# Expert lists of a mixture-of-experts stage: a one-hot over 128 places, the half carried by the moving operand, and rows normalised before they are stored

## The chip, the cores and the metric

The kernel runs on one core of a Trainium2 chip. The metric is device time in microseconds (us). TensorE (PE in the profile) does matrix products, VectorE (DVE) and ScalarE (ACT) elementwise work, GpSimd (POOL) elementwise work and the indirect transfers, SyncE (SP) issues the other transfers. Each engine runs its own instructions in order and waits for others on semaphores. Tensors lie in SBUF with 128 partitions; matrix products end in eight PSUM banks.

## The reference, cut to what matters

Three residual blocks work on 2048 tokens of 256 channels: a cross attention with a pooled context, a self attention over 32 tokens with 16 heads, and a feed-forward block with 8 experts. The change lies in the last one:

```python
xn = x_flat * jax.lax.rsqrt(jnp.mean(x_flat * x_flat, axis=-1, keepdims=True) + EPS) * norm_weight
logits = xn @ router_w.T + router_b
probs = jax.nn.softmax(logits, axis=-1)
gates, idx = jax.lax.top_k(probs.T, cap)          # cap = 2048 / 8 = 256 tokens for each expert
xe = xn[idx]
hmid = jnp.einsum('ech,efh->ecf', xe, fc1_w) + fc1_b[:, None, :]
hmid = jax.nn.gelu(hmid, approximate=False)
ye = jnp.einsum('ecf,ehf->ech', hmid, fc2_w) + fc2_b[:, None, :]
weighted = (ye * gates[..., None]).reshape(-1, h)
out = jnp.zeros((T, h), x.dtype).at[flat_idx].add(weighted)
gate_sums = jnp.zeros((T, 1), x.dtype).at[flat_idx].add(gates.reshape(-1, 1))
out = out / jnp.maximum(gate_sums, 1e-09)
```

x_flat here is the layer-normalised x, so the normalisation of a row is one scale and one shift for each token. Each expert takes the 256 tokens with the highest probability for it, and its output is added to the residual x.

## The kernel before, in words

**Ahead of the experts.** Tokens lie as 16 tiles of 128. After the attention the residual x (tile `RES`) is stored tile by tile, by SP, to the output and a second time to a scratch tensor `x2` in HBM. VectorE computes the rows' scale (`rr`) and shift (`shift`), the probabilities, and finds each expert's 256th highest value in 15 rounds of counting (L1168, with a small product on TensorE in each round). `place_t` is then the place, from 1 to 256, of every chosen token in its expert's list, and 0 for the others. Three numbers that sum up to the gate, scale and shift in bf16 each are kept in `facts` (11 values a token and expert: tile, token, 3 gate parts, 3 scale parts, 3 shift parts); GpSimd makes the scale and shift parts (`parts`, L593), ScalarE and GpSimd in turn the gate parts (L838 to L841 and L633).

**A list.** For expert e VectorE compares a ramp of 256 places with the places of 16 x 128 tokens (`onehot`, L1222): 128 x 4096 bf16. TensorE multiplies, for each of the 16 tiles and each of the two halves of 128 places, the one-hot (stationary) with 11 facts (moving) (`make_list`, L1558): 32 products into bank 7. VectorE (`listed`, L1241 to L1257) reads the token indices (`IDX`) and three sums (`WS`: gate, scale, shift) from it.

**Rows.** GpSimd gathers the 256 rows with two indirect transfers (`gather`, L642) from `x2` into `XE`, ScalarE scales and shifts them (`normed_rows`, L825), TensorE transposes them (`expert_turn`, L1588), and VectorE writes them out as a rounded part and its rest (`expert_rows`, L1269 to L1272).

**An expert on each engine.** The loop is unrolled by two. TensorE does, for expert e: `up(e)` (L1603, 32 products of 256 columns with the first weights and the rest passes), the list of expert e + 2, the transposes of expert e + 1, and `down(e)` (L1611, 48 products). ScalarE does `pick` (a copy of one expert's facts), the rows of e + 1, GELU and a rounded copy (L812, L817), and the rounded copies of the next weights (`split`, `split_down`). VectorE does the one-hot of e + 2, the rests of the hidden values (L1280), `listed`, `expert_rows(e + 1)` and `rows_out(e)` (L1292, L1294: bias, then gate). GpSimd does, in this order: `gather(e + 2)`, `up_rest(e + 2)` (L615), the first half of `down_rest(e + 1)` (L623), the two transfers of `scatter(e)` (L653, an indirect transfer that adds to the output), and the second half of `down_rest(e + 1)`. The second half of `down(e + 1)` on TensorE waits for that last one (`w2l_ready`), the scatter waits for VectorE's L1294, and the one-hot is behind L1294 on VectorE.

Of the kernel before, what the change touches and what calls it, by code (L numbers as in the profile page):

```python
# [42 lines left out]
NV = 11  # L43
# [3 lines left out]
def constants():  # L47
# [24 lines left out]
        ("ramp", np.broadcast_to(np.arange(1, CAP + 1), (P, CAP))),  # L72
# [5 lines left out]
        ("token", np.stack([np.broadcast_to(np.arange(NT), (P, NT)), np.broadcast_to(p[:, None], (P, NT))], -1).reshape(P, -1)),  # L78
# [12 lines left out]
def perceiver(nc, a, out):  # L91
# [8 lines left out]
    with ExitStack() as ctx:  # L100
# [121 lines left out]
        POS = reuse(NT * NE // 2, "X").bitcast(BF16).rearrange("p (e t) -> p e t", t=NT)  # L222
# [5 lines left out]
        facts_e = sb("facts_e", [P, NT, NV], BF16)  # L228
        ramp = sb("ramp", [P, CAP, NT], BF16)
        w_ot = ramp[:, :, :].rearrange("p c t -> p (c t)").bitcast(F32)[:, 0:DC * D].rearrange("p (c d) -> p c d", c=DC)  # L230
        OH = reuse(NT * CAP // 2, "RES").bitcast(BF16).rearrange("p (c t) -> p c t", t=NT)
# [12 lines left out]
        WS = sb("WS", [P, NE, CH, 3])  # L244
        WT = sb("WT", [P, CH])
# [121 lines left out]
        picked = sem("picked")  # L367
# [3 lines left out]
        index_step = sem("index_step")  # L371
        list_done = sem("list_done")
        idx_ready = sem("idx_ready")
        list_step = sem("list_step")
# [23 lines left out]
        x2_dram = nc.dram_tensor("x2", (TOK, D), F32).ap()  # L398
        x2_tiles = x2_dram.rearrange("(t p) d -> p t d", p=P)
# [26 lines left out]
        def indices_of(e):  # L426

            return e + CH
# [6 lines left out]
        def _(sp):  # L435
# [53 lines left out]
        def _(pool):  # L489
# [103 lines left out]
            def parts(v, x, left, count):  # L593

                for k in range(3):
                    nc.gpsimd.tensor_copy(facts[:, :, :, v + k], x).then_inc(split_step, 1)
                    pool.wait_ge(split_step, count + 2 * k + 1)
                    if k < 2:
                        nc.gpsimd.tensor_tensor(left, x, facts[:, :, :, v + k], ALU.subtract).then_inc(split_step, 1)
                        pool.wait_ge(split_step, count + 2 * k + 2)  # L600
                    x = left


            pool.wait_ge(norm_facts, 1)
            for v in range(2):
                nc.gpsimd.tensor_copy(facts[:, :, :, v], bf16c("token").rearrange("p (t v) -> p t v", v=2)[:, :, v].unsqueeze(2).broadcast_to([P, NT, NE]))
# [1104 lines left out]
```

## Time and profile before

| | |
|---|---|
| three runs | 363.76, 366.3 and 366.67 us, median 366.3 us |
| the profiled execution | 367.48 us, of which the span from first to last instruction is 365.6 us |
| busy in the span | PE 275.3 us (75%), DVE 253.6 us (69%), POOL 219.0 us (60%), ACT 156.5 us (43%) |
| chain of work that ended last | PE 41%, DVE 32%, issue 10%, DMA 6%, ACT 5%, POOL 3% |

The span has three stages: up to about 188 us the two attention blocks, from there to about 238 us the router and the choice of the tokens, then the eight experts. Busy shares are means over stages with different limits, so the stage of the experts is read by itself in the rows below. A row of the timeline says when an instruction began, how long it took, and in brackets how long its engine was idle before it and what ended that.

### The profile page before, as it was taken

How to read it: one execution, taken by the hardware profiler on the slowest of the kernel's cores; microseconds unless marked ns; L12 is line 12 of the kernel's file. 1: busy time of each engine (PE TensorE's matmuls, PEld its weight loads, DVE VectorE, ACT ScalarE, POOL GpSimd, SP SyncE). 2: the span in 40 equal slices, each digit the busy share in tenths (PEclk: the TensorE clock that was granted, in tenths of full speed). 3: DMA queues.
4: the chain of work that ended last, by engine and by line, in shares of the span. 5: the costliest groups of instructions: out<-in, count | busy, mean ns of one | idle time of the engine just before them, and what ended most of it. 6: DMA issues, size and time to landing. Idle time of an engine off the chain costs nothing.

```text
span 365.6 us, 9605 instructions
## 1 busy us (share of the span) xinstructions
PE 275.3 (75%) x3557; PEld 228.8 (63%) x3573; DVE 253.6 (69%) x683; ACT 156.5 (43%) x364; POOL 219.0 (60%) x202
## 2 busy tenths in 40 slices
PE   1977938966999999895821112799999999999891
PEld 0655736754776767673510001699999898998891
DVE  3895683598799999998357777644855838564530
ACT  2177706232444535342114000365856657573750
POOL 5659723542466667573109930236889898898653
PEclk9998966985799999998555555579999989999998
DMA  8990000350011101011035130114274566726222
GB/s 253 377 382 27 0 0 1 130 219 2 30 61 34 57 29 57 32 47 45 30 113 175 57 115 0 30 31 144 31 260 71 218 151 165 258 34 200 28 30 29
DMA packets 24930, 36.14 MB, mean 99 GB/s; under 512 B 2112, under 2 KB 19520, under 8 KB 24768
## 3 DMA queue, kind: packets, MB, share of 16 engines
q1 hardware_dynamic: 21824, 31.49, 24.9%
q0 software_dynamic: 3072, 4.20, 6.8%
q8 instruction: 22, 0.36, 0.4%
q14 instruction: 12, 0.10, 0.1%
HBM read 29.39 MB, written 6.29 MB: 98 GB/s over the span
## 4 chain that ended last, share of the span: by engine, by line
PE 41%; DVE 32%; issue 10%; DMA 6%; ACT 5%; POOL 3%; DVEq 1%; SPq 1%; ACTq 0%; POOLq 0%
PE bank L1611 10%; PE bank L1603 8%; PE bank L1446 5%; DMA RES<-x,IDX 4%; PE bank L1485 4%; DVE CTX L1168 4%; DVE X L1084 3%; PE bank L1558 3%; PE bank L1354 2%; DVE X L1063 2%; PE bank L1364 2%; DVE X L1073 2%; DVE mx L1069 2%; PE bank L1475 2%; DVE X L1059 2%
## 5 line engine op out<-in xcount | busy, mean ns | idle before, releaser
L623 POOL TENSOR_TENSOR W2l<-V,W2h 128x1024 fp32r<-128x1024 f32 x16 | 42.1, 2632 | 2.1 <-ACT W2h L806 2.1
L570 POOL TENSOR_TENSOR X<-X,cf 128x512 f32<-128x512 f32 x16 | 16.6, 1040 | 42.8 <-DVE X L1063 35.0
L653 POOL DMA_INDIRECT out<-CTX,IDX x16 | 32.7, 2044 | 12.7 <-DVE CTX L1294 10.6
L1603 PE MATMUL bank<-XETf,CTX 128*128 128x256 f32 x128 | 39.7, 392 | 0.0
L1611 PE MATMUL bank<-W2h,rounded 128*128 128x256 f32 x128 | 37.6, 294 | 2.1 <-DVE HMl L1280 1.8
L1603 PE MATMUL bank<-rounded,W1h 128*128 128x256 f32 x128 | 38.7, 384 | 0.0
L1611 PE MATMUL bank<-W2l,rounded 128*128 128x256 f32 x128 | 36.7, 287 | 0.0
L1611 PE MATMUL bank<-W2h,HMl 128*128 128x256 f32 x128 | 36.7, 286 | 0.0
L1485 PE MATMUL bank<-w_o,AT 128*128 128x264 f32 x64 | 26.4, 503 | 11.5 <-DVE X L1088 6.9
L1280 DVE TENSOR_TENSOR HMl<-bank,rounded 128x512 fp32r<-128x512 f32 x32 | 22.0, 690 | 17.9 <-ACT rounded L817 17.3
L1446 PE MATMUL bank<-rounded,XTh 128*128 128x512 f32 (+1 forms) x128 | 32.8, 383 | 0.8 <-issue 0.8
L748 ACT ACTIVATE X<-X 128x512 f32<-128x512 f32 x16 | 10.1, 632 | 51.4 <-DVE X L1073 51.4
L642 POOL DMA_INDIRECT RES<-x,IDX x16 | 16.8, 1052 | 18.1 <-PE bank L1588 8.1
L806 ACT ACTIVATE W2h<-V 128x1024 fp32r<-128x1024 f32 x16 | 16.8, 1058 | 25.3 <-PE bank L1611 20.1
L1603 PEld LDWEIGHTS bank<-rounded,W1h 128*128 128x128 f32 x128 | 25.1, 196 | 3.8
L812 ACT ACTIVATE bank<-bank,cols 128x256 f32<-128x256 f32 x64 | 25.8, 443 | 3.1 <-PE bank L1603 2.9
L1446 PEld LDWEIGHTS bank<-rounded,XTh 128*128 128x128 f32 x128 | 23.3, 210 | 6.0 <-issue 1.5
L1611 PEld LDWEIGHTS bank<-W2h,rounded 128*128 128x128 f32 x128 | 25.0, 195 | 2.8 <-issue 2.5
L1611 PEld LDWEIGHTS bank<-W2l,rounded 128*128 128x128 f32 x128 | 25.1, 196 | 0.0
L1292 DVE TENSOR_TENSOR RES<-bank,CTX 128x256 f32<-128x256 f32 x16 | 6.7, 419 | 26.5 <-PE bank L1611 26.5
L581 POOL TENSOR_TENSOR AT<-head_parts 128x256 f32<-128x256 f32 x16 | 14.8, 923 | 16.8 <-ACT head_parts L759 15.0
L1611 PEld LDWEIGHTS bank<-W2h,HMl 128*128 128x128 f32 x128 | 24.8, 193 | 0.0
(218 smaller groups left out, 774.8 us busy)
## 6 DMA issues: line engine op xcount, KB each, us to landing
CTX<-in_w SPq DMA_DIRECT2D x16, 512.0 KB, 6.6
V<-in_w SPq DMA_DIRECT2D x8, 1024.0 KB, 5.5
CTX<-in_ctx SPq DMA_DIRECT2D x4, 1024.0 KB, 11.9
X<-in_x SPq DMA_DIRECT2D x4, 512.0 KB, 6.5
out<-RES SPq DMA_DIRECT2D x16, 128.0 KB, 1.7
x<-RES SPq DMA_DIRECT2D x16, 128.0 KB, 1.8
CTX<-in_b SPq DMA_DIRECT2D x1, 1024.0 KB, 8.0
V<-in_w_qkv SPq DMA_DIRECT2D x1, 768.0 KB, 13.7
```

The source lines that it names most:

```text
L570: nc.gpsimd.tensor_tensor(KE[:, :, :, :], QKT[j % 2][:, 1, :, :].unsqueeze(2).broadcast_to([P, NP, 2, S]), f32c("half").unsqueeze(1).unsqu ...
L581: nc.gpsimd.tensor_tensor(AT[:, :, :].rearrange("p c q -> p (c q)"), head_parts[:, 0, :], head_parts[:, 1, :], ALU.add).then_inc(at_ready, 1)
L623: nc.gpsimd.tensor_tensor(W2l[:, f, :], W2[:, j, f, :], W2h[:, f, :].bitcast(F32), ALU.subtract).then_inc(w2l_ready, 1)
L642: nc.gpsimd.indirect_dma_start(XE[:, j, h, :], None, x2_dram[:, :], bass.IndirectOffsetOnAxis(ap=IDX[:, e, h:h + 1], axis=0)).then_inc(s_x ...
L653: nc.gpsimd.indirect_dma_start(out[:, :], bass.IndirectOffsetOnAxis(ap=IDX[:, e, h:h + 1], axis=0), Y[:, j, h, :], None, compute_op=ALU.ad ...
L806: nc.scalar.activation(W2h[:, f, :], W2[:, j, f, :], ACT.Copy).then_inc(w2h_ready, 1)
L812: nc.scalar.activation(bank[k][:, f * CAP:(f + 1) * CAP], bank[k][:, f * CAP:(f + 1) * CAP], ACT.Gelu, bias=cols[:, bass.ds(e * FC + (col_ ...
L1280: nc.vector.tensor_tensor(HMl[:, 2 * k:2 * k + 2, :], bank[k][:, :].rearrange("p (f s) -> p f s", f=2), HMh[:, 2 * k:2 * k + 2, :].bitcast ...
L1446: last = nc.tensor.matmul(to, x[:, c, :], w[:, c, part], start=k == 0, stop=k == len(passes) - 1)
L1485: last = nc.tensor.matmul(bank[7][:, 0:D + NE], AT[:, c, :], w_o[:, c, :], start=c == 0, stop=c == DC - 1)
L1603: last = nc.tensor.matmul(bank[f // 2][:, (f % 2) * CAP:(f % 2 + 1) * CAP], w[:, f * P:(f + 1) * P], x, start=k == 0, stop=k == len(passes ...
L1611: last = nc.tensor.matmul(bank[4 + h][:, 0:D], x[:, f, h * P:(h + 1) * P], w[:, f, :], start=f == 0 and k == 0, stop=f == FC - 1 and k == ...
```

## The change

The one-hot now runs over 128 places: `LOW` holds the place within its half, and `HIGH` a 1 for the half that a token is in. `in_half` multiplies an expert's facts with both columns of `HIGH`, so that the moving operand of the list has 2 x 5 columns and 16 products make both halves. The scale and shift leave the facts (5 values in place of 11): ScalarE normalises all 16 tiles of `RES` in place after they have gone to the output, SP stores them in four pieces to `normed_rows`, and the gather reads from there. The tile number in the facts is now held as tile times 128, so that an index is one addition.

```diff
-NV = 11
+NV = 5
...
         def indices_of(e):
-            return e + CH
+            return CH * (e + 1)
...
                 sp.dma_start(out_dram[:, t, :], RES[:, t, 0:D]).then_inc(s_res, 16)
-                sp.dma_start(x2_tiles[:, t, :], RES[:, t, 0:D]).then_inc(s_rows, 16)
             sp.wait_ge(wl_ready, DC)
             for j in range(2):
                 down_weights(j, j)
+            for q in range(4):
+                sp.wait_ge(rows_ready, (q + 1) * QT)
+                sp.dma_start(rows_tiles[:, q * QT:(q + 1) * QT, :], RES[:, q * QT:(q + 1) * QT, 0:D]).then_inc(s_rows, 16)
...
-            for k, x in enumerate((rr[:, NT:], shift[:, :])):
-                parts(5 + 3 * k, x.unsqueeze(2).broadcast_to([P, NT, NE]), rest[:, :, :], 5 * k)
...
-            pool.wait_ge(s_rows, 16 * NT)
+            pool.wait_ge(s_rows, 16 * 4)
...
             nc.scalar.activation(prob[:, :, :], logit[:, :, :], ACT.Exp).then_inc(exp_out, 1)
 
+            act.wait_ge(norm_facts, 1)
+            act.wait_ge(s_res, 16 * NT)
+            for t in range(NT):
+                nc.scalar.activation(RES[:, t, 0:D], RES[:, t, 0:D], ACT.Identity, bias=shift[:, t:t + 1], scale=rr[:, NT + t:NT + t + 1]).then_inc(rows_ready, 1)
...
             def expert(e, j, i):
                 for k in range(FB):
-                    if k == (0 if later(e, 1) else FB // 2):
-                        normed_rows(e + 1, 1 - j, i + j)
                     hidden(e, k)
...
+            then(nc.vector.reciprocal(gsum[:, :], gsum[:, :]))
             dve.wait_ge(place_turned, 1)
-            counted(nc.vector.tensor_copy(POS[:, :, :], bank[6][:, 0:P].rearrange("p (t e) -> p e t", e=NE)))
-            then(nc.vector.reciprocal(gsum[:, :], gsum[:, :]))
+            slot_of = bank[6][:, 0:P].rearrange("p (t e) -> p e t", e=NE)
+            then(nc.vector.tensor_scalar(HIGH[:, 1, :, :], slot_of, float(P), None, ALU.is_gt))
+            counted(nc.vector.scalar_tensor_tensor(LOW[:, :, :], HIGH[:, 1, :, :], -float(P), slot_of, ALU.mult, ALU.add))
+            then(nc.vector.tensor_scalar(HIGH[:, 0, :, :], slot_of, float(P), None, ALU.is_le))
             nc.vector.tensor_tensor(gate[:, :, :], gate[:, :, :], over_experts(gsum), ALU.mult).then_inc(gate_ready, 1)
...
+            def slots_low(e):
+                return nc.vector.tensor_tensor(OH[:, :, :], ramp[:, :, :], LOW[:, bass.ds(e, 1), :].broadcast_to([P, P, NT]), ALU.is_equal)
+
+            def in_half(to, e, n):
+                return nc.vector.tensor_tensor(to, facts[:, :, bass.ds(e, 1), 0:n].broadcast_to([P, NT, CH, n]),
+                                               HIGH[:, :, bass.ds(e, 1), :].rearrange("p h e t -> p t h e").broadcast_to([P, NT, CH, n]), ALU.mult)
 
             def onehot(e):
                 dve.wait_ge(list_done, e)
-                nc.vector.tensor_tensor(OH[:, :, :], ramp[:, :, :], POS[:, bass.ds(e, 1), :].broadcast_to([P, CAP, NT]),
-                                        ALU.is_equal).then_inc(onehot_ready, 1)
+                slots_low(e)
+                in_half(facts_e[:, :, :, :], e, NV).then_inc(onehot_ready, 1)
...
-            def listed(to, of, h):
+            def listed(to, of):
                 for t in range(NT):
-                    last = nc.tensor.matmul(to, OH[:, h * P:(h + 1) * P, t], of[:, t, :], start=t == 0, stop=t == NT - 1)
+                    last = nc.tensor.matmul(to, OH[:, :, t], of[:, t, :, :].rearrange("p h v -> p (h v)"), start=t == 0, stop=t == NT - 1)
                 return last
...
                 for h in range(CH):
-                    pe.wait_ge(rows_ready, CH * e + h + 1)
+                    pe.wait_ge(s_xe[j][h], 16 * (i + 1))
```

Three places show how the instructions move. First VectorE in the step of one expert, from the one-hot of e + 2 to the last rest of the hidden values of e; before:

```order
L1222 TENSOR_TENSOR RES<-ramp,X 128x4096
L1280 TENSOR_TENSOR HMl<-bank,rounded 128x512 x3
L1247 COPY WT<-bank 128x2
L1248 COPY WS<-bank 128x6
L1251 SCALAR_TENSOR_TENSOR IDX<-bank,WT 128x2
L1254 TENSOR_TENSOR WS<-WS,bank 128x6
L1256 TENSOR_TENSOR WS<-WS,bank 128x6
L1280 TENSOR_TENSOR HMl<-bank,rounded 128x512
```

and with the change (its own line numbers; the one-hot lies in `RES`):

```order
L1199 TENSOR_TENSOR RES<-ramp,X 128x2048
L1203 TENSOR_TENSOR facts_e<-X 128x160
L1249 TENSOR_TENSOR HMl<-bank,rounded 128x512 x3
L1224 TENSOR_SCALAR IDX<-bank 128x1 x2
L1225 TENSOR_REDUCE WS<-bank 128x2
L1249 TENSOR_TENSOR HMl<-bank,rounded 128x512
```

The one-hot is half as wide and is followed by a second instruction, the product of the facts with the halves.

Second, ScalarE from the exponential of the router (the first row) to the first expert; before:

```order
L789 ACTIVATE X<-X 128x128
L797 ACTIVATE W1h<-CTX 128x1024 x2
L806 ACTIVATE W2h<-V 128x1024 x2
L838 ACTIVATE X<-X 128x128
L841 ACTIVATE X<-X 128x128 x2
L825 ACTIVATE RES<-RES,WS 128x256 x2
L830 ACTIVATE facts_e<-X 128x176
L812 ACT_TABLE_LOAD
```

and with the change:

```order
L776 ACTIVATE X<-X 128x128
L781 ACTIVATE RES<-RES,shift,rr 128x256 x16
L789 ACTIVATE W1h<-CTX 128x1024 x2
L798 ACTIVATE W2h<-V 128x1024 x2
L817 ACTIVATE X<-X 128x128
L820 ACTIVATE X<-X 128x128 x2
L804 ACT_TABLE_LOAD
```

The sixteen row tiles stand ahead of the first weights' copies, and the gathered rows and the pick are gone, here and in every expert.

Third, TensorE's first lists, up to the list of expert 1, before and then with the change:

```order
L1558 MATMUL bank<-X,RES 128x2 x32
L1558 MATMUL bank<-X,RES 128x11 x32
L1588 MATMUL bank<-cf,RES 128x128 x4
L1558 MATMUL bank<-X,RES 128x11 x32
```

```order
L1527 MATMUL bank<-facts_i,RES 128x4 x16
L1527 MATMUL bank<-facts_e,RES 128x10 x16
L1547 MATMUL bank<-cf,RES 128x128 x4
L1527 MATMUL bank<-facts_e,RES 128x10 x16
```

Every list has 16 products in place of 32, here and in the experts.

## Rows read from the trace of the kernel before

**Rows 1.** Windows of experts 3 and 4: length, busy us of PE, PEld, DVE, ACT, POOL, clock, DMA share, GB/s.
```profile
283.70:300.68 16.98, 16.10 (x127) 15.48 (x126) 11.04 (x17) 9.74 (x18) 15.22 (x8) 0.90 0.58 168
300.68:315.70 15.02, 14.63 (x127) 14.00 (x126) 10.22 (x17) 9.71 (x18) 13.26 (x8) 1.00 0.64 191
```
**Rows 2.** The chain that ended last, experts 0, 1, 3 and 7: start, us, what.
```profile
238.19 8.72 PE bank L1603 x40
246.91 1.99 PE bank L1558 x32
249.39 5.66 PE bank L1611 x48
255.05 6.26 PE bank L1603 x40
293.65 7.20 PE bank L1611 x48
345.16 6.28 PE bank L1603 x40
```
**Rows 3.** Timeline of POOL: start, us, engine line op, out<-in, [idle before <-what ended it].
```profile
280.73 1.01 POOL L642 DMA_INDIRECT RES<-x,IDX  x1 [0.17 <-issue]
285.39 2.36 POOL L623 TENSOR_TENSOR W2l<-V,W2h 128x1024 fp32r<-128x1024 f32 x1
288.71 3.73 POOL L653 DMA_INDIRECT out<-CTX,IDX  x1 [0.97 <-DVE CTX L1294]
292.75 1.57 POOL L653 DMA_INDIRECT out<-CTX,IDX  x1 [0.30 <-issue]
296.89 1.01 POOL L642 DMA_INDIRECT RES<-x,IDX  x1 [0.16 <-issue]
...
304.88 1.63 POOL L653 DMA_INDIRECT out<-CTX,IDX  x1 [0.97 <-DVE CTX L1294]
306.81 2.02 POOL L653 DMA_INDIRECT out<-CTX,IDX  x1 [0.30 <-issue]
311.42 1.01 POOL L642 DMA_INDIRECT RES<-x,IDX  x1 [0.16 <-issue]
```
**Rows 4.** Timeline of DVE beside it.
```profile
284.02 0.42 DVE L1292 TENSOR_TENSOR RES<-bank,CTX 128x256 f32<-128x256 f32 x1 [3.47 <-PE bank L1611]
284.60 3.31 DVE L1294 TENSOR_SCALAR CTX<-RES,WS 128x256 f32<-128x256 f32 x1 [0.15 <-DVE RES L1292]
288.66 2.28 DVE L1222 TENSOR_TENSOR RES<-ramp,X 128x4096 bf16<-128x4096 bf16 x1
...
305.08 2.29 DVE L1222 TENSOR_TENSOR RES<-ramp,X 128x4096 bf16<-128x4096 bf16 x1 [0.17 <-issue]
```
**Rows 5.** The halved one-hot of the first list: duration ns min/median/max, starts, shapes.
```profile
L1228 DVE TENSOR_TENSOR RES<-ramp,X x2: 1217/1380/1542, 226.9 to 228.0; 128x2048 bf16<-128x2048 bf16 x2
```
**Rows 6.** Timeline from the gates to the first expert, all engines.
```profile
226.64 0.29 DVE L1216 TENSOR_TENSOR X<-X,gsum 128x128 f32<-128x128 f32 x1
...
230.77 1.16 POOL L642 DMA_INDIRECT RES<-x,IDX  x1 [0.81 <-POOL X L633]
...
234.94 0.60 ACT L825 ACTIVATE RES<-RES,WS 128x256 f32<-128x256 f32 x1 [0.57 <-DMA RES<-x,IDX]
...
236.08 2.11 PE L1558 MATMUL bank<-X,RES 128*128 128x11 bf16 x32
...
237.12 0.47 DVE L1272 SCALAR_TENSOR_TENSOR rounded<-bank,cols,rounded 128x256 fp32r<-128x256 f32 x1
```
**Rows 7.** Timelines of ACT and POOL while VectorE counts.
```profile
193.04 0.31 ACT L789 ACTIVATE X<-X 128x128 f32<-128x128 f32 x1 [8.84 <-DVE X L1154]
209.45 3.60 POOL L629 COPY ramp<-cb 128x4096 bf16<-128x4096 bf16 x1
```
**Rows 8.** Timelines of POOL and PE at the end of expert 6.
```profile
338.63 2.95 POOL L623 TENSOR_TENSOR W2l<-V,W2h 128x1024 fp32r<-128x1024 f32 x1
339.27 0.36 PE L1611 MATMUL bank<-W2h,rounded 128*128 128x256 f32 x1 [1.83 <-DVE HMl L1280]
```

More of the change, by code:

```diff
@@ L591, in _ @@
             attention_steps(pool, step)
[L593 to L601, printed above, removed]
             pool.wait_ge(norm_facts, 1)
             for v in range(2):
-                nc.gpsimd.tensor_copy(facts[:, :, :, v], bf16c("token").rearrange("p (t v) -> p t v", v=2)[:, :, v].unsqueeze(2).broadcast_to([P, NT, NE]))
-            for k, x in enumerate((rr[:, NT:], shift[:, :])):
-                parts(5 + 3 * k, x.unsqueeze(2).broadcast_to([P, NT, NE]), rest[:, :, :], 5 * k)
+                nc.gpsimd.tensor_copy(facts[:, :, :, v], bf16c("token").rearrange("p (t v) -> p t v", v=2)[:, :, v].unsqueeze(2).broadcast_to([P, NT, NE])).then_inc(split_step, 1)
             def up_rest(e, j):
@@ L817, in hidden @@
                 nc.scalar.activation(HMh[:, 2 * k:2 * k + 2, :], bank[k][:, :].rearrange("p (f s) -> p f s", f=2), ACT.Copy).then_inc(hmh_ready, 1)
-            def normed_rows(e, j, i):
-                act.wait_ge(ws_ready, e + 1)
-                for h in range(CH):
-                    act.wait_ge(s_xe[j][h], 16 * (i + 1))
-                    scale, bias = (WS[:, bass.ds(e, 1), h, k:k + 1].rearrange("p e k -> p (e k)") for k in (1, 2))
-                    nc.scalar.activation(XE[:, j, h, :], XE[:, j, h, :], ACT.Identity, bias=bias, scale=scale).then_inc(rows_ready, 1)
-            def pick(e):
-                act.wait_ge(list_done, e)
-                nc.scalar.activation(facts_e[:, :, :], facts[:, :, bass.ds(e, 1), :].rearrange("p t e v -> p t (e v)"), ACT.Copy).then_inc(picked, 1)
             for j in range(2):
@@ L854, in _ @@
             for j in range(2):
-                pick(j + 2)
                 expert(j, j, 0)
@@ L858, in _ @@
                 for j in range(2):
-                    pick(2 * i + (j + 2))
                     expert(2 * i + j, j, i)
@@ L1225, in first_onehot @@
-            def first_onehot(h):
-                half = slice(h * P, (h + 1) * P)
-                nc.vector.tensor_tensor(OH[:, half, :], ramp[:, half, :], POS[:, 0:1, :].broadcast_to([P, P, NT]),
-                                        ALU.is_equal).then_inc(onehot_ready, 1)
-            def first_index(h):
-                dve.wait_ge(index_done, h + 1)
-                tile, within = (bank[4 + h][:, v:v + 1] for v in range(2))
-                nc.vector.tensor_copy(WT[:, h:h + 1], within).then_inc(index_step, 1)
-                dve.wait_ge(index_step, h + 1)
-                nc.vector.scalar_tensor_tensor(IDX[:, 0, h:h + 1], tile, float(P), WT[:, h:h + 1], ALU.mult, ALU.add).then_inc(idx_ready, 1)
+                slots_low(e)
@@ L1239, in listed, with first_index @@
+                in_half(facts_e[:, :, :, :], e, NV).then_inc(onehot_ready, 1)
+            def first_index():
+                dve.wait_ge(index_done, 1)
+                for h in range(CH):
+                    nc.vector.tensor_scalar(IDX[:, 0, h:h + 1], bank[4][:, 2 * h:2 * h + 1], bank[4][:, 2 * h + 1:2 * h + 2], None, ALU.add).then_inc(idx_ready, 1)
             def listed(e):
```

84 lines of the change are left out of this document (31 added, 53 removed).

## The prediction

> **What bounds the kernel now.** I read the windows of the expert stage first. Experts 3 and 4 take 16.98 and 15.02 us; in the first of them TensorE is busy 16.10 us and GpSimd 15.22 us [rows 1]. So two engines are near their limit, and a busy share alone doesn't say which one ends last.
>
> The chain of waits tells how TensorE's expert is made up (expert 0 and 1, where nothing else is on it): list 1.99 us, transposes, down 5.66 us, up 6.26 us; from the start of a list at 246.91 to the end of the next up at 261.31 (255.05 + 6.26) that is 14.40 us without a gap [rows 2]. In expert 3 the down product took 7.20 us in place of 5.66 [rows 2]: its second half waited for the weight rest that GpSimd writes last in its turn, and the granted clock fell too (0.90 in the window [rows 1]).
>
> So I read GpSimd's own turn, from gather to gather: 280.73 to 296.89 is 16.16 us, 296.89 to 311.42 is 14.53 us [rows 3]. The difference lies in the scatter. A free one takes 1.57 us; the one at 288.71 takes 3.73 us [rows 3]. VectorE's one-hot began at 288.66, 0.05 us ahead of it, and ran until 290.94; the scatter ends at 292.44, 1.50 us later, about a whole free scatter [rows 3, 4]. At 304.88 the scatter began 0.20 us ahead of the one-hot (305.08) and took 1.63 us; the second transfer, from 306.81, met the one-hot's tail (until 307.37) and took 2.02 us, again ending 1.46 us behind it [rows 3, 4]. So a one-hot that starts first holds the scatter to its end. It starts so close to the scatter because both follow L1294, which itself ran 3.31 us because GpSimd was in its subtraction until 287.75 (285.39 + 2.36) [rows 3, 4]. Of the five turns between the gathers of experts 2 to 7, three show a held scatter, one a free first transfer, and the first only a held second one.
>
> From expert 2 on GpSimd's turn, then, is what ends last, with TensorE close behind. A shorter list on TensorE alone would be waited away.
>
> **The change, part by part, in expert time.**
>
> *Lists on TensorE.* 16 products of 10 columns in place of 32 of 11. 32 products take 1.99 us at the full clock and 2.11 us at the low one [rows 2, 6], so it is the count that costs; a list takes 1.0 us less. TensorE alone would need 13.4 us for an expert.
>
> *One-hot on VectorE.* 128x4096 takes 2.28 us [rows 4]. 128x2048 took 1.217 us when undisturbed and 1.542 us at most [rows 5]; I take 1.22. The product of facts and halves (128x160, a stride of 0 in one operand) isn't in the trace: the nearest rows are two-input instructions of 128x128 in 0.29 us and 128x256 in 0.42 us [rows 4, 6]; I take 0.32, less 0.09 of overlap. Together 1.45 us (bounds 1.4 to 1.95): what holds a scatter shrinks by 2.28 - 1.45 = **0.83 us** (0.3 to 0.9).
>
> *GpSimd's turns.* Held: 16.16 - 0.83 = 15.33 us. Free: 14.53 less the 0.45 us that the one-hot's tail cost the second transfer (2.02 against 1.57 [rows 3]), 14.08 us. The turn of expert 0 had such a tail too and saves about as much: 0.5. Both stay above TensorE's 13.4, so GpSimd leads from expert 1 or 2 on.
>
> The Trainium skill ("SBUF — State Buffer", Who interferes with whom) says that a two-input VectorE instruction keeps only GpSimd's reads waiting, and infers that generating a transfer's descriptors isn't held by it. By that the sum would lose its 0.83 us terms; the scatter of 3.73 us [rows 3] speaks against it here, and the rival "old turn" below has the case.
>
> *Up to the first expert.* Splitting the places takes two more VectorE instructions ahead of the gates (0.29 us each [rows 6], partly overlapped), so the three-part split of the gates and the gather behind it come 0.45 us later than 230.77 [rows 6]. The gathered rows go to TensorE without ScalarE's 0.60 us [rows 6]: together 0.15 us earlier. The list behind the transposes ends 1.05 us sooner, but now VectorE's rows (until 237.59 [rows 6]) end last, so up(0) starts about 0.85 us ahead of its 238.19 [rows 2]. It runs at the low clock at first (8.72 us against 6.26 [rows 2]); if the clock rises at the same instant as before, half of the lead is lost. Then comes list 2, 1.0 us shorter. In sum **1.5 us** (0.9 to 1.9) at the gather of expert 2.
>
> *Rows ahead of the store.* ScalarE gets 16 more instructions of at most 0.60 us [rows 6], 9.6 us, from 193.35 [rows 7]; the weights' copies, GpSimd's subtractions and the ramp move back by as much. Before, the ramp ended at 213.05 (209.45 + 3.60 [rows 7]); GpSimd starts earlier without the scale and shift parts, the ramp is half as long, and VectorE wants it only at 226.9 [rows 5]. The stores of 2 MB have from 203 to 230.8. Cost: 0. The cover is VectorE's counting; if the stores landed after 230.8, each microsecond more would be one on the path. On SP four issues replace sixteen, past two loads of second weights; the next weights (expert 2) follow some 3 us later, with more than 30 us until they are used. GpSimd's queue only loses instructions ahead of the lists.
>
> *ScalarE and VectorE in an expert.* ScalarE loses two row instructions and the pick, and with them its wait for the gather ahead of GELU. This shows once: in expert 6, GELU waited for the rows of expert 7, and TensorE sat 1.83 us ahead of down(6), which then had its first half behind the last weight rest at 338.63 + 2.95 = 341.58 [rows 8]. With half of 5.66 us [rows 2] after that rest, down(6) could have ended at 344.41; up(7) followed it at 345.16 [rows 2]. So **0.75 us**. VectorE's shorter `listed` is hidden by GpSimd's turn: 0. TensorE now waits for the gather itself, which lands ahead of GELU's end: 0.
>
> **The sum.** 1.5 (to the gather of expert 2) + 0.5 (turn 0) + 3 x 0.83 (held turns) + 0.45 (the free turn) + 0.75 (expert 6) = 5.7 us. Expert 7 and the end stay as they are. The profiled execution took 367.48 us, which gives 361.8; the median of the runs shown, 366.3, is 1.2 below it, so I name 366.3 - 5.7 = **360.6 us**. With the bounds of its own terms (held turns 3 x 0.3 to 0.9, start 0.9 to 1.9) this case spans 3.5 to 6.4 us of gain: 359.9 to 362.8.
>
> **Rivals.**
> - *The scatter wins.* The order of one-hot and scatter hangs on 0.05 us [rows 3, 4]. If the scatter starts first in the three held turns as well, each is 14.08 in place of 15.33: 3.75 us more, 356.8. For it: it happened at 304.88. Against it: VectorE's instructions between L1294 and the one-hot are the same in number.
> - *Old turn.* The scatter is held by something that the width of the one-hot doesn't change, or the second two-input instruction holds it as long as the half saved. Then GpSimd's turns stay 16.16 and 14.53 us and what remains is 1.5 + 0.75: 364.0. Against it: both ends at 1.50 and 1.46 us behind the one-hot [rows 3, 4].
> - *Slower: the clock rises late.* Between the gates and up(0) TensorE has half as many products in its lists. Up(0) at 8.72 us lies between 6.26 at the full clock and twice that, 12.5 [rows 2]. If the clock rose only after down(0), up(0) would cost 3.8 us more and down(0) 5.66 us more, 9.5 in all: 370.1. It decides from 5.7 us on, that is with down(0) a third at the low clock. Against it: what filled TensorE before the clock rose was mostly up(0) itself, and that is unchanged.
> - *The lists aren't halved in time.* Excluded, nearly: 16 products would have to take as long as 32.
>
> **Chances.** Forecast 0.52, the scatter wins 0.14, old turn 0.20, late clock 0.07, others 0.07. One per cent (3.7 us) is about what a measurement of this kernel can tell from no change. Below 362.6 lie most of the forecast and all of the first rival: faster 0.66; old turn and the forecast's weak end: same 0.26; late clock and half of the others: slower 0.08. The range takes in the first two rivals: 355.8 to 364.8.
>
> **What would show it.** In the changed profile: lists of 16 products in about 1.0 us; GpSimd's gathers 15.3 us apart (14.1 where the scatter starts first); a held scatter of 2.9 us that ends 1.5 us behind the end of VectorE's second instruction; the second half of down waiting for the last weight rest in experts 3 to 6; no wait of TensorE for ScalarE ahead of down(6); the sixteen row instructions over before 203 and no wait of GpSimd for the stores. The forecast is wrong if gathers lie 16 us apart, if TensorE runs without gaps at 13.4 us, or if up(0) takes more than 10 us.

## The result, and the profile after

The changed kernel takes 360.25 us (median of four runs, 359.73 to 361.28) against 365.69 us of the kernel before beside it; the ratio is **0.9873 (95% interval 0.9836 to 0.991)**, 1.3% faster. A second set of runs, made beside the last experiments, gave 358.17 against 364.85 us, 0.983 (0.9787 to 0.9872). The two intervals overlap between 0.9836 and 0.9872, a gain of 4.7 to 6.0 us. The prediction was 5.7 us and 360.6 us, inside its range of 355.8 to 364.8.

The profiled execution took 359.73 us, its span 357.9 us. First the windows of experts 3 and 4 (length, busy us of PE, PEld, DVE, ACT and POOL, clock, DMA share, GB/s), which answer to [rows 1]:

```profile
279.00:293.95 14.95, 13.89 (x109) 13.07 (x108) 9.71 (x16) 8.70 (x15) 13.20 (x8) 1.00 0.61 177
293.95:308.00 14.05, 13.62 (x109) 13.00 (x109) 9.84 (x16) 8.71 (x15) 12.30 (x8) 1.00 0.65 185
```

The experts went from 16.98 and 15.02 us to 14.95 and 14.05. The first difference is larger than what the change gives, as in the window before the granted clock was 0.90 and the down product took 7.20 us [rows 1, 2]. GpSimd's busy time fell by 2.0 and 1.0 us, although it does the same instructions in an expert. About half of that is where the windows, which begin with TensorE's up product, cut GpSimd's subtractions; the other half was waiting inside the scatter. How, the timelines of DVE and POOL around the scatter of expert 2 show (start, us, engine, line, operation, in brackets the idle time before it and what ended it; L1199 is the one-hot, L1203 the product with the halves, L640 the scatter, L629 the gather, L610 the rest of the second weights). They answer to [rows 3, 4]:

```profile
279.71 3.24 DVE L1263 TENSOR_SCALAR CTX<-RES,WS 128x256 f32<-128x256 f32 x1
...
283.43 0.35 DVE L1263 TENSOR_SCALAR CTX<-RES,WS 128x256 f32<-128x256 f32 x1 [0.15 <-DVE RES L1261]
283.70 1.22 DVE L1199 TENSOR_TENSOR RES<-ramp,X 128x2048 bf16<-128x2048 bf16 x1
283.75 2.67 POOL L640 DMA_INDIRECT out<-CTX,IDX  x1 [0.95 <-DVE CTX L1263]
284.84 0.32 DVE L1203 TENSOR_TENSOR facts_e<-X 128x160 bf16 x1
...
286.72 1.57 POOL L640 DMA_INDIRECT out<-CTX,IDX  x1 [0.31 <-issue]
287.76 2.94 POOL L610 TENSOR_TENSOR W2l<-V,W2h 128x1024 fp32r<-128x1024 f32 x1
...
290.87 1.01 POOL L629 DMA_INDIRECT RES<-normed_rows,IDX  x1 [0.16 <-issue]
```

The one-hot still begins 0.05 us ahead of the scatter, but it ends at 284.92, and the scatter ends 1.50 us behind that, at 286.42, as it did before. It takes 2.67 in place of 3.73 us. The second instruction, until 285.16, doesn't move that end. What the change leaves is the first row: the gate's product takes 3.24 us in place of 0.35, as it lasts until GpSimd's subtractions are over, and GpSimd then sits idle for 0.95 us ahead of the scatter.

The chain of waits (start, us, what) shows the other side:

```profile
236.17 8.83 PE bank L1562 x40
245.00 1.01 PE bank L1527 x16
246.50 5.65 PE bank L1570 x48
...
287.76 2.95 POOL W2l L610
290.83 3.12 PE bank L1570 x24
...
331.58 2.41 POOL W2l L610
334.04 3.12 PE bank L1570 x24
337.16 6.31 PE bank L1562 x40
```

A list of 16 products takes 1.01 us. The second half of the down product (x24) waits for the last weight rest in experts 3, 5 and 6: GpSimd's turn ends last there, not TensorE.

**Where the time came from.** The stages ahead of the router vary between executions of any of these kernels: the exponential of the router began between 189.88 and 193.95 us in the fourteen traces of this study, and the granted clock between 80 and 120 us went with it (0.88 to 0.91 in the five earliest, 0.79 or 0.80 in the five latest). So I count from the exponential on, in three parts: to GpSimd's first gather of expert 2, from there to that of expert 7, and on to the end of the span.

| us | to gather 2 | gather 2 to 7 | to the end | sum |
|---|---|---|---|---|
| before, two traces | 57.04, 57.00 | 77.58, 77.60 | 37.94, 37.55 | 172.56, 172.15 |
| after, two traces | 54.77, 54.81 | 72.93, 73.00 | 37.80, 37.84 | 165.50, 165.65 |
| gain | 2.2 | 4.6 | 0 | 6.8 |

The five turns between the gathers went from 14.46, 16.19, 16.16, 14.53 and 16.24 us to 13.49, 15.10, 15.11, 14.09 and 15.14.

### The profile page after: what moved, and what is told of

Its sections match the earlier page's. It is cut to its first block, busy times and chain, and to the rows that moved or that the text cites. A ratio compares the mean times of both kernels' runs of the same rounds, so it can differ in the third digit from the quotient of the medians.

```text
span 357.9 us, 9240 instructions
## 1 busy us (share of the span) xinstructions
PE 266.9 (75%) x3429; PEld 217.2 (61%) x3429; DVE 245.8 (69%) x675; ACT 155.8 (44%) x358; POOL 206.2 (58%) x192
## 4 chain that ended last, share of the span: by engine, by line
PE 41%; DVE 34%; issue 11%; POOL 4%; ACT 3%; DMA 2%; DVEq 1%; SPq 1%; POOLq 0%; ACTq 0%
PE bank L1570 10%; PE bank L1562 8%; PE bank L1415 5%; PE bank L1454 4%; DVE CTX L1142 4%; PE bank L1323 3%; DVE CTX L1263 3%; DVE X L1058 3%; POOL W2l L610 2%; DVE X L1037 2%; PE bank L1333 2%; DVE X L1047 2%; DVE mx L1043 2%; PE bank L1444 2%; DVE X L1033 2%
## 5 line engine op out<-in xcount | busy, mean ns | idle before, releaser
L610 POOL TENSOR_TENSOR W2l<-V,W2h 128x1024 fp32r<-128x1024 f32 x16 | 42.0, 2629 | 0.0
L570 POOL TENSOR_TENSOR X<-X,cf 128x512 f32<-128x512 f32 x16 | 16.6, 1039 | 41.7 <-DVE X L1037 37.6
L640 POOL DMA_INDIRECT out<-CTX,IDX x16 | 28.5, 1780 | 14.6 <-DVE CTX L1263 12.4
L1570 PE MATMUL bank<-W2l,rounded 128*128 128x256 f32 x128 | 35.9, 280 | 0.0
L1570 PE MATMUL bank<-W2h,HMl 128*128 128x256 f32 x128 | 35.8, 280 | 0.0
L1249 DVE TENSOR_TENSOR HMl<-bank,rounded 128x512 fp32r<-128x512 f32 x32 | 21.2, 686 | 13.1 <-ACT rounded L809 12.3
L1570 PEld LDWEIGHTS bank<-W2h,rounded 128*128 128x128 f32 x128 | 24.1, 188 | 4.7 <-issue 2.5
L629 POOL DMA_INDIRECT RES<-normed_rows,IDX x16 | 16.8, 1051 | 15.5 <-PE bank L1547 7.1
L602 POOL TENSOR_TENSOR W1l<-CTX,W1h 128x1024 fp32r<-128x1024 f32 x8 | 19.0, 2381 | 9.6 <-ACT W1h L789 9.4
L1323 PE MATMUL bank<-w_in,HT 128*128 128x256 f32 x64 | 21.5, 469 | 3.7 <-ACT HT L676 2.4
```

The lines of the kernel that those rows point to most:

```text
L602: nc.gpsimd.tensor_tensor(W1l[:, j, :], W1[:, j, 0, :], W1h[:, j, :].bitcast(F32), ALU.subtract).then_inc(w1l_ready, 1)
L610: nc.gpsimd.tensor_tensor(W2l[:, f, :], W2[:, j, f, :], W2h[:, f, :].bitcast(F32), ALU.subtract).then_inc(w2l_ready, 1)
L629: nc.gpsimd.indirect_dma_start(XE[:, j, h, :], None, rows_dram[:, :], bass.IndirectOffsetOnAxis(ap=IDX[:, e, h:h + 1], axis=0)).then_inc(s ...
L640: nc.gpsimd.indirect_dma_start(out[:, :], bass.IndirectOffsetOnAxis(ap=IDX[:, e, h:h + 1], axis=0), Y[:, j, h, :], None, compute_op=ALU.ad ...
L1249: nc.vector.tensor_tensor(HMl[:, 2 * k:2 * k + 2, :], bank[k][:, :].rearrange("p (f s) -> p f s", f=2), HMh[:, 2 * k:2 * k + 2, :].bitcast ...
L1323: last = nc.tensor.matmul(bank[2 + n % 2][:, 0:D], HT[:, n % 2, c, :], w_in[:, c, :], start=c == 0, stop=c == DC - 1)
```

## The experiments

Each ran beside the kernel before; ratios are to it, with a 95% interval. Except where the text says so, only work was added or moved. The theory behind the prediction is that a comparison running on VectorE holds the scatter, and that GpSimd's turn ends last; the rivals are that the shorter lists, or the rows, are the gain.

**The one-hot made twice**

```diff
                 dve.wait_ge(list_done, e)
+                if later(e, 2):
+                    nc.vector.tensor_tensor(OH2[:, :, :], ramp[:, :, :], LOW[:, bass.ds(e, 1), :].broadcast_to([P, P, NT]), ALU.is_equal)
                 slots_low(e)
```

> The changed kernel with one more one-hot of 128x2048 (into a spare tile) ahead of the one-hot of experts 2 to 7, so that VectorE compares for about 2.4 us as it did before the change. Theory A (GpSimd's turn ends last, and the comparison holds the scatter to its end): the held scatters go back from 2.6 to about 3.8 us, the three held turns from 15.1 to about 16.3 us, the free turn and turn 0 get their tail back (0.45 and 0.5): about +4.3 us, 364.5 us. Theory B (what the change saved is TensorE's lists and the way to the first expert; the width of the comparison doesn't matter): turns stay at 15.1 and 14.1 us, at most +1 us, 360.3 to 361.3 us. It tells the one-hot's part apart from the lists'.

Measured: 360.81 us, 0.9866 (0.981 to 0.9921), the changed kernel's ratio. VectorE and GpSimd:

```profile
286.04 1.22 DVE L1211 TENSOR_TENSOR OH<-ramp,X 128x2048 bf16<-128x2048 bf16 x1
286.09 2.67 POOL L641 DMA_INDIRECT out<-CTX,IDX  x1 [0.95 <-DVE CTX L1266]
287.18 1.22 DVE L1200 TENSOR_TENSOR RES<-ramp,X 128x2048 bf16<-128x2048 bf16 x1
...
289.06 1.57 POOL L641 DMA_INDIRECT out<-CTX,IDX  x1 [0.30 <-issue]
```

The scatter ended at 288.76, 1.50 us behind the end of the **first** comparison (287.26), and the second one (287.18 to 288.40) ran beside it. So my theory A missed: it isn't the time that VectorE spends on comparing. The reading left is that the scatter waits for the one instruction that runs when it begins, and that the next one doesn't hold it. The free turn and turn 0 did get longer (14.64 and 14.15 us): from gather 2 to gather 7 it is 74.13 us, 1.2 more than in the changed kernel.

**One wide instruction again.** The test of that reading: the same 1.1 us more on VectorE, but in one instruction.

```diff
-        ramp = sb("ramp", [P, P, NT], BF16)
+        ramp = sb("ramp", [P, CAP, NT], BF16)
...
-                return nc.vector.tensor_tensor(OH[:, :, :], ramp[:, :, :], LOW[:, bass.ds(e, 1), :].broadcast_to([P, P, NT]), ALU.is_equal)
+                n = CAP if later(e, 2) else P
+                return nc.vector.tensor_tensor(OH[:, 0:n, :], ramp[:, 0:n, :], LOW[:, bass.ds(e, 1), :].broadcast_to([P, n, NT]), ALU.is_equal)
```

> The changed kernel with the one-hot of experts 2 to 7 over 256 places in one instruction again (128x4096; the lists use the first 128, so the outputs are the same). Doubling it in two instructions cost next to nothing and the scatter ended 1.49 us behind the first of the two. Theory A (a scatter is held by the one VectorE instruction that runs when it begins, to the end of that instruction, so the length of a single comparison counts): the held scatters take 3.7 us, the held turns 16.2 us, the others get the tail of 0.5 us: about +4 us against the changed kernel, 364.3 us, ratio to before 0.997. Theory B (the width doesn't count, the gain came from the lists and the start): at most +1 us, 361 us, ratio 0.990.

Measured: 363.48 us, 0.9942 (0.9907 to 0.9977). Held scatters take 3.67, 3.73 and 3.74 us again and the held turns 16.14, 16.18 and 16.24 us; from gather 2 to gather 7 it is 77.17 us against 73.0. Theory A holds for the turns; the time came out 0.8 us better than it said.

**The one-hot split, in the kernel before**

```diff
-                nc.vector.tensor_tensor(OH[:, :, :], ramp[:, :, :], POS[:, bass.ds(e, 1), :].broadcast_to([P, CAP, NT]),
-                                        ALU.is_equal).then_inc(onehot_ready, 1)
+                for h in range(CH):
+                    half = slice(h * P, (h + 1) * P)
+                    last = nc.vector.tensor_tensor(OH[:, half, :], ramp[:, half, :], POS[:, bass.ds(e, 1), :].broadcast_to([P, P, NT]), ALU.is_equal)
+                last.then_inc(onehot_ready, 1)
```

> The kernel before the change with each one-hot of 128x4096 in the experts made by two instructions of 128x2048; nothing else is changed, TensorE still has 32 products. Theory A (the single instruction holds the scatter): held scatters end 1.5 us behind the first half, they take 2.6 in place of 3.7 us and the held turns 15.1 in place of 16.2 us, three times 1.06 us: 3.2 us less than before, 361.3 to 362.5 us, ratio 0.991. Theory B (the scatter waits until VectorE has done with the one-hot as a whole, or the split isn't what counts): no difference, ratio 0.998 to 1.002.

Measured: 361.71 us, **0.9906 (0.9875 to 0.9938)**, on theory A's number. The timeline of both engines (the two halves stand in one row, x2):

```profile
284.17 2.35 DVE L1224 TENSOR_TENSOR RES<-ramp,X 128x2048 bf16<-128x2048 bf16 x2
284.22 2.66 POOL L653 DMA_INDIRECT out<-CTX,IDX  x1 [0.97 <-DVE CTX L1296]
```

VectorE does as much as before and for as long, and the scatter takes 2.66 in place of 3.73 us. From gather 2 to gather 7 it is 74.71 us: two instructions in place of one give 2.9 of the 4.6 us that the whole change gives there. (The other 0.6 us of this trace lie ahead of gather 2, where up(0) took 8.02 us in place of 8.72.)

**And split once more, in the changed kernel**

```diff
-                slots_low(e)
+                if later(e, 2):
+                    for q in (slice(0, P // 2), slice(P // 2, P)):
+                        nc.vector.tensor_tensor(OH[:, q, :], ramp[:, q, :], LOW[:, bass.ds(e, 1), :].broadcast_to([P, P // 2, NT]), ALU.is_equal)
+                else:
+                    slots_low(e)
```

> The changed kernel with each one-hot of experts 2 to 7 in two instructions of 128x1024. Theory A (the single instruction holds): 0.65 us each, held scatters of 2.05 in place of 2.65 us, held turns of 14.5 us, 3 x 0.6 us less than the changed kernel: ratio 0.982. Theory B (below some length the scatter's own start decides, or TensorE's 13.4 us and its wait for the last weight rest take over): the same as the changed kernel, ratio 0.987.

Measured: **355.99 us, 0.9767 (0.9735 to 0.9798)**; the changed kernel beside it, on the same chip, 358.17.

```profile
280.73 1.28 DVE L1211 TENSOR_TENSOR RES<-ramp,X 128x1024 bf16<-128x1024 bf16 x2
280.78 2.13 POOL L640 DMA_INDIRECT out<-CTX,IDX  x1 [0.96 <-DVE CTX L1267]
```

A piece takes 0.68 us. Held scatters of 2.07 to 2.14 us, held turns of 14.60 us: 1.6 us less from gather 2 to gather 7 (71.41). This version beats both kernels.

**The scatter first**

```diff
             def expert(e, j, i):
+                hidden_rest(e, [0])
                 onehot(e + 2)
-                hidden_rest(e, range(FB - 1))
+                hidden_rest(e, range(1, FB - 1))
```

> The changed kernel with two VectorE steps in another order: the first rest of the hidden values (128x512, it waits for ScalarE) now stands ahead of the one-hot, so that the one-hot no longer follows right behind the gate's product that releases the scatter. Theory A (the scatter is held because a comparison that starts 0.1 us ahead of it runs on VectorE): all scatters take about 1.6 us, all five turns about 14.1 us, 3 x 1.05 us less than the changed kernel: about 357 us. The price is a list that is late by less than the 0.5 to 1 us that it has to spare. Theory B (the held scatter waits for something of its own, such as the transfer before it, and the comparison only ends by chance where it does): turns stay at 15.1 us, within 0.5 us of the changed kernel's 360.3 us.

Measured: 356.93 us, 0.9775 (0.973 to 0.9821): theory A.

```profile
284.89 0.68 DVE L1249 TENSOR_TENSOR HMl<-bank,rounded 128x512 fp32r<-128x512 f32 x1
284.93 1.62 POOL L640 DMA_INDIRECT out<-CTX,IDX  x1 [0.96 <-DVE CTX L1263]
285.49 1.22 DVE L1199 TENSOR_TENSOR RES<-ramp,X 128x2048 bf16<-128x2048 bf16 x1
...
286.86 1.57 POOL L640 DMA_INDIRECT out<-CTX,IDX  x1 [0.30 <-issue]
```

The scatter began 0.04 us behind the subtraction and ran free; the comparison that began 0.56 us later didn't hold it either. All five turns are 14.1 us (70.49 us from gather 2 to 7, the shortest of all). That makes turn 0 longer, by 0.6 us: its second scatter now meets the one-hot's tail (2.17 us).

**The scatter first, in the kernel before** (the same move)

```diff
             def expert(e, j, i):
+                hidden_rest(e, [0])
                 onehot(e + 2)
-                hidden_rest(e, range(FB - 1))
+                hidden_rest(e, range(1, FB - 1))
```

> The kernel before the change with the same one move alone: the first rest of the hidden values ahead of the one-hot. Theory A (the comparison of 2.28 us holds the scatter): held scatters of 3.73 us become 1.6 us or meet at most the one-hot's tail, the held turns go from 16.16 to 14.1 to 14.6 us, some 4.5 to 6 us less: 360 to 361.2 us, about what the whole change gives. If the one-hot then meets the second transfer instead, 1.5 us less of it. Theory B (the comparison isn't what holds it): no difference, 365 to 366 us.

Measured: **384.66 us, 1.0525 (1.0476 to 1.0575)**, 20 us slower, and neither theory had it. The scatters are free (1.62 us). The timelines of ACT, DVE and POOL between experts 1 and 2, and TensorE's list (L1559):

```profile
270.11 0.34 ACT L830 ACTIVATE facts_e<-X 128x176 bf16 x1
270.35 1.08 ACT L825 ACTIVATE RES<-RES,WS 128x256 f32<-128x256 f32 x2
...
271.33 0.78 ACT L812 ACTIVATE bank<-bank,cols 128x256 f32<-128x256 f32 x2
...
272.77 0.69 DVE L1280 TENSOR_TENSOR HMl<-bank,rounded 128x512 fp32r<-128x512 f32 x1 [2.01 <-ACT rounded L817]
...
273.38 5.51 DVE L1222 TENSOR_TENSOR RES<-ramp,X 128x4096 bf16<-128x4096 bf16 x1
...
273.81 2.92 POOL L623 TENSOR_TENSOR W2l<-V,W2h 128x1024 fp32r<-128x1024 f32 x1
...
279.02 2.15 PE L1559 MATMUL bank<-facts_e,RES 128*128 128x11 bf16 x32 [3.69 <-DVE RES L1222]
```

ScalarE does the pick and the rows of the next expert ahead of GELU, so the first rest of the hidden values comes 2.01 us late, and the one-hot, which used that time, now stands behind it. It then meets GpSimd's subtraction, which reads the two weights from SBUF: the one-hot ends 2.16 us behind the end of that subtraction (276.73), that is, it had hardly run when it was shut out, and takes 5.51 us. The next three turns show the same: the one-hots begin 0.55, 0.68 and 0.59 us ahead of the subtraction and end 2.16 or 2.17 us behind it. Only in turn 0 did the one-hot keep its 2.28 us. It began 0.94 us ahead there, and the subtraction took 3.62 in place of 2.92 us:

```profile
256.85 2.28 DVE L1222 TENSOR_TENSOR RES<-ramp,X 128x4096 bf16<-128x4096 bf16 x1
257.79 3.62 POOL L623 TENSOR_TENSOR W2l<-V,W2h 128x1024 fp32r<-128x1024 f32 x1
```

Between experts 1 and 2 TensorE waits 3.69 us for its list; the granted clock is 0.84 from 280 to 340 us in place of 0.91 to 1.00 (in stretches of 20 us), and from the second turn on a turn takes 20.0 to 20.5 us. With the change ScalarE has neither pick nor rows there, and the same move gains. That it is the rows ahead of GELU is read from this chain; no run took them away alone.

**The list run twice**

```diff
                 if later(e, 1):
                     pe.wait_ge(ws_ready, e)
+                if later(e, 2):
+                    listed(bank[7][:, 0:CH * NV], facts_e)
                 listed(bank[7][:, 0:CH * NV], facts_e).then_inc(list_done, 1)
```

> The changed kernel with the list of experts 2 to 7 run twice on TensorE (32 products in place of 16, the first result overwritten). Theory A (GpSimd's turn ends last in the held turns, so TensorE's second microsecond a list is waited away there): it shows only in the first turns and the free one, where TensorE has no slack: +1.0 to 1.5 us, 361.3 to 361.8 us, ratio 0.991. Theory B (the shorter list is what the change gains, 1 us an expert): +6 us, 366 us, ratio 1.003.

Measured: 361.08 us, 0.9889 (0.9855 to 0.9924): theory A. In the trace 1.0 us is lost in turn 0 (14.48 us) and 0.5 us ahead of it, where list 2 is 1.0 us longer and up(0) happened to be 0.4 us shorter (8.38 us); the other turns stay 15.12, 15.12, 14.09 and 15.17 us. TensorE is now on the chain in nearly every step, and yet no later: its slack in a held turn was about the microsecond that was added.

**The rows alone**

```diff
-                slots_low(e)
-                in_half(facts_e[:, :, :, :], e, NV).then_inc(onehot_ready, 1)
+                nc.vector.tensor_tensor(OH[:, :, :], ramp[:, :, :], LOW[:, bass.ds(e, 1), :].broadcast_to([P, CAP, NT]),
+                                        ALU.is_equal).then_inc(onehot_ready, 1)
...
-            def listed(to, of):
+            def listed(to, of, h):
                 for t in range(NT):
-                    last = nc.tensor.matmul(to, OH[:, :, t], of[:, t, :, :].rearrange("p h v -> p (h v)"), start=t == 0, stop=t == NT - 1)
+                    last = nc.tensor.matmul(to, OH[:, h * P:(h + 1) * P, t], of[:, t, :], start=t == 0, stop=t == NT - 1)
```

> One part of the change alone: rows normalised on ScalarE ahead of the store, 5 facts in place of 11, no rows on ScalarE in the experts; but the one-hot over 256 places in one instruction, 32 products a list and the copy of the facts on ScalarE as before. Theory A: GpSimd's turns stay 16.2 (three held), 14.5 and 14.5 us; what is left is 0.75 us in expert 6 and about 0.5 to 1 us ahead of the first expert: 1.3 to 1.8 us less than before, 363 to 364.4 us, ratio 0.9960. Theory B (the rows were what GELU, the list and so the scatter waited for): 3 us or more, ratio at most 0.992.

Measured: 363.48 us, 0.9964 (0.993 to 0.9998): theory A. The turns are those of before (77.59 us from gather 2 to 7), and 1.6 us are won ahead of gather 2. Up(0) begins 1.05 us sooner behind the exponential there; the other 0.55 us is up(0) itself (8.17 us), which differs from trace to trace by when the granted clock rose.

**The rows back on ScalarE**

```diff
+            def rows_copied(e, j, i):
+                act.wait_ge(ws_ready, e + 1)
+                for h in range(CH):
+                    act.wait_ge(s_xe[j][h], 16 * (i + 1))
+                    nc.scalar.activation(XE[:, j, h, :], XE[:, j, h, :], ACT.Copy).then_inc(xe_copied, 1)
...
                 for k in range(FB):
+                    if k == (0 if later(e, 1) else FB // 2):
+                        rows_copied(e + 1, 1 - j, i + j)
                     hidden(e, k)
```

> The changed kernel, but ScalarE copies the gathered rows in place ahead of GELU, where it scaled them before the change, and TensorE waits for that copy. Theory A (the rows on ScalarE cost little while GpSimd's turn ends last, and show at the first expert and in expert 6): 0.5 us at the first expert and 0.75 us in expert 6, +1.0 to 1.3 us against the changed kernel, ratio 0.990. Theory B (they delayed GELU and so VectorE in every expert): +3 us or more, ratio 0.995 or above.

Measured: 360.07 us, 0.9879 (0.9835 to 0.9924), against 0.983 of the changed kernel beside it, with overlapping intervals. The chain at the end of expert 6:

```profile
320.22 7.19 DMA RES<-normed_rows,IDX
327.44 0.42 ACT RES L789
...
330.19 5.86 PE bank L1581 x48
336.05 6.29 PE bank L1573 x40
```

The wait that I saw before the change is back, GELU behind the rows and down(6) in one piece, and still up(7) begins 17.15 us behind the gather of expert 7, as against 17.03 in the changed kernel. From the exponential on, this trace is even shorter than that of the changed kernel (165.15 us against 165.65). But up(0) took 8.14 us in it, against 8.82, by when the granted clock rose; it began 0.4 us later, which is theory A's 0.5 us at the first expert. So the trace has a cost of about half a microsecond, hidden by the clock, and the times have 1.9 us; the run doesn't settle the size. The 3 us in the turns of theory B are excluded: from gather 2 to gather 7 it is 73.02 us.

**A slower comparison**

```diff
+        LOWF = sb("LOWF", [P, NE, NT])
...
-                slots_low(e)
+                if later(e, 2):
+                    nc.vector.tensor_tensor(OH[:, :, :], ramp[:, :, :], LOWF[:, bass.ds(e, 1), :].broadcast_to([P, P, NT]), ALU.is_equal)
+                else:
+                    slots_low(e)
```

> The changed kernel with the one-hot of experts 2 to 7 compared with places in fp32 (one copy of 128x128 more, ahead of the experts); ramp and one-hot stay bf16. By the fp32 rows of the trace (0.29 us for 128 and 0.69 us for 512 elements a partition, about 1.04 ns an element) it takes 2.2 us in place of 1.22. Theory A (only the bf16 comparison at 0.6 ns an element shuts out the scatter: with the scatter put first, a subtraction of 128x512 ran as it began and did not hold it): scatters of 1.6 us, turns of 14.1 to 14.6 us, 1.5 to 3 us less than the changed kernel although VectorE is slower: ratio 0.980 to 0.983. Theory B (whatever VectorE runs on SBUF when the scatter begins holds it to its end): scatters of 3.6 us, turns of 16.1 us, +3 us: ratio 0.995.

Measured: 363.06 us, 0.9953 (0.9927 to 0.998): theory B, on its number.

```profile
286.86 2.29 DVE L1211 TENSOR_TENSOR RES<-ramp,LOWF 128x2048 bf16<-128x2048 bf16 x1
286.91 3.73 POOL L641 DMA_INDIRECT out<-CTX,IDX  x1 [0.96 <-DVE CTX L1267]
```

The scatter ends 1.49 us behind a comparison that runs at half the speed, so the speed of its form is not what holds. What sets the subtraction of the scatter-first run apart is then another thing. It isn't its length either, as a comparison of 0.68 us held the scatter. The rows show one more case of it, in the changed kernel itself: in expert 6, which has no one-hot, three such subtractions in a row run beside a free scatter.

```profile
328.05 2.11 DVE L1249 TENSOR_TENSOR HMl<-bank,rounded 128x512 fp32r<-128x512 f32 x3
328.10 1.61 POOL L640 DMA_INDIRECT out<-CTX,IDX  x1 [0.96 <-DVE CTX L1263]
```

What is left is that the subtraction reads one operand from PSUM (`bank`), where the comparison reads both from SBUF, and that it is another operation and writes fp32. No run changed one of these alone.

**The kernel before and the changed kernel once more**

> The kernel before the change, unchanged, for a second trace. The first profiled execution was 367.48 us, above all its timed runs, and had a fall of the granted clock at 294 to 297 us, in the down product of expert 3 (7.20 us). Theory A (the pattern of held and free scatters belongs to the program, the clock's fall to that one execution): three turns of 16.2 us and one of 14.5 us again, up(0) again between 8 and 9 us, no fall in the experts, 365 to 366 us. Theory B (the fall belongs to the program and is part of what the change saved): it is there again at the same place.

Measured: one run, 368.04 us. Turns of 14.46, 16.19, 16.16, 14.55 and 16.24 us again, so the pattern belongs to the program. But so does the fall of the clock: it stood between 294 and 300 us in the windows of this trace too (0.75, 0.50 and 0.90 in 2 us each), so theory A missed there. The down product of 7.1 to 7.2 us that it makes is also in the traces of the doubled one-hot (once), the rows alone and the slower comparison (twice each), and from gather 2 to 7 the rows alone takes 77.59 us as the kernel before does with one such fall: it lies beside GpSimd's turn and costs nothing.

> The changed kernel, unchanged, beside the next three runs and for a second trace. Its first ratio to before was 0.987 from four runs. Expected: 0.985 to 0.989, turns of 15.1 (three) and 14.1 us again. If it comes out at 0.990 or above, the parts add up to more than the whole.

Measured: 358.17 us, 0.983 (0.9787 to 0.9872), turns of 13.54, 15.12, 15.10, 14.10 and 15.14 us.

## Why the prediction was right, step by step

**GpSimd's turn ends last** held: but for the slowed kernel, the runs order by the time from gather 2 to gather 7 within their intervals, and the list run twice costs nothing in the held turns. One reading behind it was wrong. I had the second half of down(3) wait for the weight rest; in that trace TensorE has no gap there, and its 7.20 us come from the granted clock alone (0.54 and 0.60 in the windows 294 to 296 and 296 to 298). In all of that trace TensorE waited once for a weight rest, for 0.25 us.

**Held turns, 3 x 0.83 us: mis-sized.** They gave 1.08 each, 3.24 us. The failing step is the sum of 1.22 + 0.23 us in "what holds a scatter": the product with the halves doesn't prolong the hold, as the one-hot made twice shows for a whole second comparison. I had the mechanism as "held to the end of the comparing" and the runs showed "held to the end of the one instruction that is running when it begins". The first would not have led to the split, which gave 2.9 us in the turns without any of the rest.

**Turn 0, 0.5 us: mis-sized**, it gave 0.95. GpSimd lost its tail there (0.6 us), and the list that TensorE ran ahead of it was 1 us shorter. Either one put back costs the turn its own amount: 14.15 us with the one-hot made twice, 14.48 with the list run twice. **The free turn, 0.45 us**: 0.44.

**The start, 1.5 us: mis-sized**, it gave 2.2, outside my 0.9 to 1.9. The gather came 0.3 us later behind `place_t` (I said 0.45), and VectorE's counting ended 0.2 us sooner, which I hadn't counted. The main difference is the lead of up(0), which began 1.4 us sooner behind the exponential where I had 0.85. The rest is the clock: I took half of the lead as lost, and in both traces of the changed kernel only 0.1 us was (8.83 and 8.82 us against 8.72 and 8.67 of before). That part is luck: in three of the experiments, with nearly the same work up to there, up(0) took 9.40 to 9.44 us, and in two 8.38 and 8.60. The rows alone account for about 1.05 us of the lead.

**Expert 6, 0.75 us: failed.** up(7) begins 17.06 us behind the gather of expert 7, where it began 17.50 us behind it before (at 345.16 [rows 2], the gather at 327.66). But in the second trace of the kernel before it was 17.03 us. TensorE waited 0.67 us ahead of down(6) there, not 1.83, and the second half of down(6) followed the last weight rest, as it does with the change. So I had priced a wait of one execution, and the term is nothing. And the half of down that starts behind the weight rest takes 3.12 us, not half of 5.66. From gather 7 to the end nothing is gained: 37.8 us in place of 37.9 and 37.6.

So the sum of 5.7 stood against 6.8 in the traces and 4.7 to 6.0 in the times: three terms too small, by 0.75, 0.45 and 0.7 us, and one of 0.75 us that wasn't there. (The upper end of its own range adds up to 6.3 us, not 6.4.) That the errors cancel in part is luck. And 360.6 came near 360.25 partly by its base: I started from 366.3 us, while the kernel before gave medians of 364.5 to 365.7 in the sets of runs since.

**Rows ahead of the store at nothing** held: the sixteen instructions took less than I allowed,

```profile
192.62 7.96 ACT L781 ACTIVATE RES<-RES,shift,rr 128x256 f32<-128x256 f32 x16
```

and nothing waited for them or for the stores.

**The rivals.** The late clock and the old turn didn't come. "The scatter wins" didn't come by itself either, as the same gap of 0.05 us remained, but the scatter-first run made it come and gave 2.5 us more in the turns, where I had priced it at 3.75 (three turns of 1.0 us, less the 0.6 us of turn 0). For the old turn I had taken support from the Trainium skill ("SBUF — State Buffer", Who interferes with whom), as if by it the transfer were not held at all. What the page says is that a two-input instruction of VectorE with both inputs in SBUF contends with a GpSimd instruction that reads SBUF, and that one with a single input there, outside the two-port modes, doesn't. The runs agree with that in each case: both kinds of comparison held the scatter, which reads its list of indices (`IDX`) from SBUF, and the subtraction with one operand in PSUM didn't (1.62 us). Its inference, that generating descriptors isn't held by such an instruction, agrees with the second comparison of the one-hot made twice, which ran beside the scatter. That the reading of the indices is the held part is argued, not shown.

## What to carry to other kernels

Where VectorE and GpSimd run side by side, look at which instruction is running when the other engine's begins: one long instruction there costs its whole rest, and cutting it in pieces, or putting another kind of instruction in that place, can be worth more than doing less work. A stage's gain is best read between two marks on the engine that ends last; the stages ahead varied here by 4 us between executions, nearly as much as the gain. And an order that gains in one version can lose in another: the same move gave 2.5 us in the turns of one kernel and cost 20 us in its predecessor, by what another engine did ahead of it.

## What had not been expected of the hardware

- An indirect scatter that begins while VectorE compares ends 1.45 to 1.51 us behind the end of that one instruction, whether it runs 0.68, 1.22 or 2.29 us and in bf16 or against fp32; a second comparison right behind it adds nothing. A gather is held in the same way: the first one of expert 1 in the changed kernel, at 236.94, took 1.88 us (those from expert 2 on took 0.94 to 1.01) and ended 0.82 us behind the one-hot.
- A subtraction of 128x512 with one operand in PSUM, begun 0.04 us ahead of the scatter, didn't hold it (1.62 us), nor did three in a row, begun 0.05 us ahead (1.61 us).
- The other way about, one-hots that began 0.43 to 0.68 us ahead of GpSimd's subtraction were shut out until that had ended and took 5.51 to 5.78 in place of 2.28 us; one that began 0.94 us ahead wasn't, and the subtraction took 0.70 us longer.
- With nearly the same work ahead of it up(0) took 8.02 to 9.44 us in the fourteen traces, by when in it the granted clock rose from its lower level (1.2 GHz) to the higher (2.4 GHz).
